# Moving a gated per-head branch out of the second sequence's banks and into both first layers

**Trace summary.** How to read it: one execution, slowest core, us unless ns; L and a number is a source line. 1 busy time by engine, 2 the same in 40 slices (tenths; PEclk the granted TensorE clock), 3 DMA queues, 4 the chain that set the end, 5 groups by cost and what they waited for, 6 DMA issues and landing times.

```text
span 215.0 us, 4220 instructions; the slowest of 8 cores (211.7 to 215.0 us)
## 1 busy us (share of the span) xinstructions
PE 184.4 (86%) x1564; PEld 154.6 (72%) x1564; DVE 140.0 (65%) x439; ACT 124.2 (58%) x279; POOL 62.3 (29%) x73
## 2 busy tenths in 40 slices
PE   3748598976989987799988797888999999999994
PEld 3624378555667865687766596767999999999994
DVE  2346957477765776647896344668769999944632
ACT  3246355673478765677863666358835663859550
POOL 0453269932040053240316610101003005660000
PEclk9997889999999999999999969999999999999999
DMA  5999999000200002000000039000000000000001
GB/s 98 317 281 353 313 356 280 12 3 0 49 3 0 0 3 50 0 3 0 6 0 0 3 95 327 21 0 2 3 2 0 3 0 2 3 0 3 0 0 49
DMA packets 5394, 14.19 MB, mean 66 GB/s; under 512 B 461, under 2 KB 3327, under 8 KB 4991
## 3 DMA queue, kind: packets, MB, share of 16 engines
q1 hardware_dynamic: 4655, 9.76, 15.0%
q0 software_dynamic: 432, 3.58, 4.8%
q10 hardware_dynamic: 288, 0.59, 1.4%
HBM read 12.60 MB, written 0.26 MB: 60 GB/s over the span
## 4 chain that ended last, share of the span: by engine, by line
PE 68%; DVE 15%; ACT 12%; issue 3%; DMA 1%; DVEq 0%; ACTq 0%
PE ps L914 58%; PE ps L921 5%; PE ps L917 5%; ACT bufC L529 3%; DVE bufB L626 2%; DVE ge L801 2%; DVE xn L667 2%; ACT bufA L496 1%; DMA ident<-in_ident 1%; DVE stats L653 1%; DVE qk_n L747 1%; ACT bufB L517 1%; ACT ge L552 1%; ACT bufB L499 1%; DVE newt L626 1%
## 5 line engine op out<-in xcount | busy, mean ns | idle before, releaser
L378 POOL TENSOR_TENSOR bufA<-bufB,tab_sin 128x512 f32<-128x512 f32 x16 | 23.1, 1457 | 47.8 <-DVE qk_n L748 24.5
L914 PE MATMUL ps<-m_w,qkT 128*128 128x128 f32 x256 | 31.2, 276 | 0.0
L586 ACT ACTIVATE qkT<-ps,small 128x256 f32<-128x256 f32 x64 | 25.4, 474 | 9.5 <-PE ps L914 9.4
L914 PEld LDWEIGHTS ps<-m_w,qkT 128*128 128x128 f32 x256 | 29.8, 192 | 0.2 <-ACT qkT L586 0.2
L914 PE MATMUL ps<-x_hi,m_w_hi 128*128 128x256 f32 x64 | 20.1, 314 | 0.0
L914 PE MATMUL ps<-x_hi,m_w_lo 128*128 128x256 f32 x64 | 18.0, 281 | 0.0
L914 PE MATMUL ps<-x_lo,m_w_hi 128*128 128x256 f32 x64 | 17.9, 280 | 0.0
L771 DVE TENSOR_REDUCE ssq<-ps 128x8 f32<-128x1024 f32 x8 | 9.8, 1220 | 11.8 <-PE ps L914 11.8
L917 PE MATMUL ps<-ident,bufB 128*128 128x128 f32 x104 | 14.9, 278 | 1.3 <-DVE bufB L626 1.3
L914 PEld LDWEIGHTS ps<-qkT 64*128 64x128 f32 (+1 forms) x256 | 12.2, 161 | 5.3 <-issue 3.4
L914 PE MATMUL ps<-qkT 64*64 64x64 f32 (+2 forms) x256 | 15.5, 271 | 0.0
(11 more groups left out here) (205 smaller groups left out, 428.6 us busy)
## 6 DMA issues: line engine op xcount, KB each, us to landing
m_w<-in_m_w SPq DMA_DIRECT2D x2, 2048.0 KB, 18.2
m_w_hi<-in_m_w POOLq DMA_DIRECT2D x1, 2048.0 KB, 23.1
vmix<-v SPq DMA_DIRECT2D x8, 130.0 KB, 6.2
qkT<-in_wqkv SPq DMA_DIRECT2D x1, 768.0 KB, 20.5
wqkv_hi<-in_wqkv POOLq DMA_DIRECT2D x1, 768.0 KB, 18.0
bufC<-in_w SPq DMA_DIRECT2D x1, 684.0 KB, 13.0
w_hi<-in_w POOLq DMA_DIRECT2D x1, 684.0 KB, 14.0
tables<-in_tables ACTq DMA_DIRECT2D x1, 512.0 KB, 7.3
```

Of the source, the lines that this page charges most:

```text
L378: return nc.gpsimd.tensor_tensor(bufA[:, j, hs].rearrange("p h (a n) -> p h a n", a=2), halves[:, :, ::-1], tab, ALU.mult)
L586: last = nc.scalar.activation(hbuf[:, s, a % 2, 2 * t + i, :], bank[:, 1 - t, S * i:S * (i + 1)], ACT.Relu, bias=m_b1[:, a, 2 * t + i:2 * ...
L914: return nc.tensor.matmul(out, a, b, start=start, stop=stop, skip_group_check=shared)
```

**Timings so far.**

- time, median of 3 runs: 217.32 us (216.24 to 217.84)
- the profiled execution, its own time: 216.76 us
- its span on the slowest core (core 6): 215.0 us
- spans of all cores: 211.7 to 215.0 us
- granted TensorE clock, mean, core 6: 0.976 (others 0.983 to 0.984)
- PE busy: 184.4 us (86%)
- DVE / ACT / POOL busy: 140.0 / 124.2 / 62.3 us
- chain that ended last: PE 68%, DVE 15%, ACT 12%, issue 3%, DMA 1%

**Computes.**

```python
# x: (16, 256, 128); every core has two of the 16 sequences
xn = layernorm(x)
x = x + fast(xn) + layers(xn)            # first half
xn = layernorm(x)
x = x + sparse_attention(xn) + mixture_of_8_experts(xn)

# fast(xn): S = 256 is one chunk, so only the first weights are used and keys and values drop out
q = l2_normalize(per_head(rms_norm(xn @ Wq.T) * q_norm))    # 4 heads of 32
o = W1[h] @ (silu(W0[h] @ q) * (W2[h] @ q))                # hidden 64 per head

# layers(xn), twice:
h = shift_token(x); q, k, v = split(h @ wqkv)              # 8 heads of 64
q, k = rotary(l2norm(q) * qs, l2norm(k) * ks)
x = x + local_attention(q, k, v) @ wo                      # window 64
h = layernorm(shift_token(x)) * lg + lb
a, g = split(h @ w1 + b1)                                  # 341 + 341
x = x + (a * gelu(g)) @ w2 + b2
```

**Patch.**

- The gated branch is cut in two strands of work. `fw_q`, `fw_norm` and `fw_unit` (strand `e`) make the normalised queries of both sequences, in one bank (bank 3 of `ps1`) and in `tables` instead of `bufA`.
- The rest, `fw_turn`, `fw_up`, `fw_act`, `fw_down`, is one strand for each sequence (`f`, `g`), in that sequence's own banks 1 to 3: turn and up after its attention output is turned, the tanh at the head of ScalarE's `gate` beat of layer 0 (where the bias and scale of the norm, `x_hi` and `hnT`, now stand behind it), the down product after the layer's gated product.
- The second sequence's `qk` waits no more for `res_ready`: its second tile waits for the query norms (`fwn_ready`). Layer 1's second tile of `qk` waits for its own sequence's `res_ready`. The hidden products of layer 0 wait for the branch's products on VectorE. The halves of the hidden layer have other banks.
- One table set for tanh and gelu is named where before each took its own.
- `w1` and `wqkv1` are staged in the place of `m_w2`; `m_w1` is loaded there when both are split; `m_w2` is loaded by GpSimd's queue after the last split. Only two splits stand ahead of the first layer's end in GpSimd's order (before: ten).
- All four orders are new.

```diff
-FAST_WEIGHTS = [("fw_q", 0, 0), ("fw_norm", 0, 0), ("fw_turn", 0, 0), ("fw_up", 0, 0), ("fw_act", 0, 0), ("fw_down", 0, 0)]
+FAST_QUERIES = [("fw_q", 0, 0), ("fw_norm", 0, 0), ("fw_unit", 0, 0)]
+FAST_WEIGHTS = [("fw_turn", 0, 0), ("fw_up", 0, 0), ("fw_act", 0, 0), ("fw_down", 0, 0)]
 
 
 
 SPLITS = ([("split_w1", l, h) for l in range(DEPTH) for h in range(2)] + [("split_qkv", DEPTH - 1, k) for k in range(3)]
           + [("split_up", e, 0) for e in range(EXPERTS)])
-
-
-STRANDS = {"a": (0, MAIN), "b": (1, MAIN), "f": (1, FAST_WEIGHTS), "p": (0, ATTENTION), "q": (1, ATTENTION),
+N_SPLITS = len(SPLITS)
+SPLITS = SPLITS + [("load_w2", 0, 0)]
+
+
+STRANDS = {"a": (0, MAIN), "b": (1, MAIN), "e": (1, FAST_QUERIES), "f": (0, FAST_WEIGHTS), "g": (1, FAST_WEIGHTS), "p": (0, ATTENTION), "q": (1, ATTENTION),
            "m": (0, MIXTURE), "n": (1, MIXTURE), "w": (0, SPLITS)}
 
 TURNS = {
-    "PE": "aaabbfaaaaaaaaaafffaaffbaabbbbbbaaaaaaaaaabbabbababaabbaaabbaaaabbaabbbbbbbaabababbaabbbaabbbbaabbaaaaaabbababbbabbaaabbabbabbbbpbpmmmmmbmmbmmmbbbmmmmbmbmqqmmmnnnnmmmnnnmnnnnmmmnnnmnnnnnmmmnnnnmnqqqqqqqqqqqqnnppppppppppppmmmnnnnnqqqqppppnpqpnnqmnabmnwwwwwwwwwwwwwww",
...
+    "PE": "aaaaaaaaabbbeaaaaaaaabbaabbbbbbaabbaaaaaaaffababaabbaffbbaabbaaaaaabbbbbgbbaagbababbaabggaabbaabbbbbbaaaaabbaabbabbabbaaabbabbabbbbpbpmmmmmbmmbmmmbbbmmmmbmbmmmqmmqnnnnmmmnnnnnnnmnnnnmmmnmmmnnnmnnnnmppppppppppppnnnnqqqqqqqqqqqqmmnnnppppnqqqqpqnnnpqmnabeemnwwwwwwwwwwwwwwww",
...
-    "Pool": "aaaaaaaaaaaawwwwwwwwwwbbbbbbbbaaaaaaaaaaaaaaaaabbbbaaaaaaaaaaaaabbbbbbbbbbbbbbbbbwwbbbbbbbbbbbbbaaaaaaaaaaaaaaaaawwwaaaaabbbbbbbbbbbbbbbbbbbbbbpppppppppppqppppqqqqqqqqqqqqqqaabbffffffpppppqqqqqmmmmmmmmmmmmmmmmmmmmmmmmmmmmmmmmmmmmnnnnnnnnnnnnnnnnnnnnnnnnnnnnnnnnnnnn",
...
+    "Pool": "aaaaaaaaaaaabbbbwwbbbbbbbbaaaaaaaaaaaaaaaaawwwwwaaaaaaaaaaaaabbbbbbbbbbbbbbbbbbbbbbbbbbbbbbwaaaaaaaaaaaaaaaaawwwwwwwwaaaaabbbbbbbbbbbbbbbbbbbbbbpppppppppppppppqqqqqqqqqqqqqqqaabbeeeffffggggpppppqqqqqmmmmmmmmmmmmmmmmmmmmmmmmmmmmmmmmmmmmnnnnnnnnnnnnnnnnnnnnnnnnnnnnnnnnnnnn",
...
-        inA = bufA[:, TILES:NT].rearrange("p t a b -> p (t a b)")
-        q0, q0s = (inA[:, k * NT * P:(k + 1) * NT * P].rearrange("p (n d) -> p n d", n=NT) for k in range(2))
-        q0T = inA[:, 2 * NT * P:3 * NT * P].rearrange("p (s n) -> p s n", s=SLOTS)
-        th = inB[:, 1, 0:2 * NT * P].rearrange("p (s a n) -> p s a n", s=SLOTS, a=2)
-
-
-
-        w1 = inC[:, 1, 0:DEPTH * 2 * HALF].rearrange("p (l n) -> p l n", l=DEPTH)
-        wqkv1 = qkT[:, 1].rearrange("p c n -> p (c n)")[:, 0:3 * INNER]
+        q0, q0s = (tables[:, k * NT * P:(k + 1) * NT * P].rearrange("p (n d) -> p n d", n=NT) for k in range(2))
+        q0T = yT
+        th = tables[:, 0:2 * NT * P].rearrange("p (s a n) -> p s a n", s=SLOTS, a=2)
+
+
+
+        staged = m_w2[:].rearrange("p e c n -> p (e c n)")
+        w1 = staged[:, 0:DEPTH * 2 * HALF].rearrange("p (l n) -> p l n", l=DEPTH)
+        wqkv1 = staged[:, DEPTH * 2 * HALF:DEPTH * 2 * HALF + 3 * INNER]
         m_w1 = m_w2[:].rearrange("p e c n -> p e (c n)")
...
-        psf = ps[1]
...
             load("wqkv1", wqkv1, w["wqkv"][1])
-            load("m_w1", m_w1, w["m_w1"])
-            load("m_b2", m_b2[:], w["m_b2"])
 
...
-            mix_values(1, 0)
-            sp.wait_ge(weights_split, len(SPLITS))
-            load("m_w2", m_w2[:], w["m_w2"])
-            mix_values(1, 1)
+            sp.wait_ge(weights_split, SPLITS.index(("split_up", 0, 0)))
+            load("m_w1", m_w1, w["m_w1"])
+            load("m_b2", m_b2[:], w["m_b2"])
+            for s in slots:
+                mix_values(1, s)
...
+                if name == "load_w2":
+                    pool.wait_ge(weights_split, N_SPLITS)
+                    nc.gpsimd.dma_start(m_w2[:], w["m_w2"]).then_inc(loaded["m_w2"], 16)
...
-                    for u in slots:
-                        act.wait_ge(g["qT0_done"], u + 1)
-                        nc.scalar.copy(q0T[:, u, :], psf[:, 2 * u, 0:S]).then_inc(g["qT0_ready"], 1)
-                if name == "fw_up":
-                    for u in slots:
-                        act.wait_ge(g["gu_done"], u + 1)
-                        for i in range(2):
-                            last = nc.scalar.activation(th[:, u, i, :], psf[:, 2 * u + i, 0:S], ACT.Tanh, scale=0.5)
-                        last.then_inc(g["th_ready"], 1)
-                    nc.scalar.preload_act_table_set(LN_EXP)
+                    act.wait_ge(g["qT0_done"], s + 1)
+                    nc.scalar.copy(q0T[:, s, :], bank[:, 1, 0:S]).then_inc(g["qT0_ready"], 1)
...
                 if name == "turn":
-                    if (s, a, t) == (1, 0, 0):
-
-                        act.wait_ge(weights_split, SPLITS.index(("split_qkv", DEPTH - 1, 2)) + 1)
                     act.wait_ge(gs["qkT_done"][s], unit(a, t))
...
-                if name == "ln_out":
+                if name == "gate" and a == 0:
+
+                    nc.scalar.preload_act_table_set(GELU_TANH)
+                    act.wait_ge(g["gu_done"], s + 1)
+                    for i in range(2):
+                        nc.scalar.activation(th[:, s, i, :], bank[:, 1 + i, 0:S], ACT.Tanh, scale=0.5).then_inc(g["th_ready"], 1)
+                if name == ("gate" if a == 0 else "ln_out"):
                     act.wait_ge(loaded["small"], 16)
                     act.wait_ge(gs["mlp_product"][s], product(a, "hnT"))
...
-                        src = bank[0:n, 1, c * S:(c + 1) * S] if c < 2 else bank[0:n, 2, 0:S]
+                        src = bank[0:n, 3, c * S:(c + 1) * S] if c < 2 else bank[0:n, 1, 0:S]
...
-                if name == "fw_turn":
+                if name == "fw_unit":
...
                 if name == "fw_act":
 
-                    for u in slots:
-                        dve.wait_ge(g["th_ready"], u + 1)
-                        for i in range(2):
-                            last = nc.vector.scalar_tensor_tensor(th[:, u, i], th[:, u, i], 1.0, psf[:, 2 * u + i, 0:S], ALU.add, ALU.mult)
-                        link(last)
-                        for i in range(2):
-                            last = nc.vector.scalar_tensor_tensor(th[:, u, i], th[:, u, i], 0.5, psf[:, 2 * u + i, S:2 * S], ALU.mult, ALU.mult)
-                        last.then_inc(g["hid_ready"], 1)
+                    opened = []
+                    for i in range(2):
+                        dve.wait_ge(g["th_ready"], 2 * s + i + 1)
+                        opened.append(linked(nc.vector.scalar_tensor_tensor(th[:, s, i], th[:, s, i], 1.0, bank[:, 1 + i, 0:S], ALU.add, ALU.mult)))
+                    for i in range(2):
+                        dve.wait_ge(dve_link, opened[i])
+                        nc.vector.scalar_tensor_tensor(th[:, s, i], th[:, s, i], 0.5, bank[:, 1 + i, S:2 * S], ALU.mult, ALU.mult
+                                                       ).then_inc(g["hid_ready"], 1)
                 if name == "fw_down":
-                    for u in slots:
-                        dve.wait_ge(g["o0_done"], u + 1)
-                        us = slice(TILES * u, TILES * (u + 1))
-                        vt(res[:, us], psf[:, 2 * u + 1, 0:S].rearrange("p (t n) -> p t n", t=TILES), x0[:, us], ALU.add
-                           ).then_inc(g["res_ready"], 1)
+                    dve.wait_ge(g["o0_done"], s + 1)
+                    vt(res[:, js], bank[:, 3, 0:S].rearrange("p (t n) -> p t n", t=TILES), x0[:, js], ALU.add).then_inc(g["res_ready"], 1)
                 if name == "norm":
-                    if (s, a, t) == (1, 0, 0):
-
-                        dve.wait_ge(weights_split, SPLITS.index(("split_w1", DEPTH - 1, 1)) + 1)
                     dve.wait_ge(gs["qk_sq"][s], unit(a, t))
...
                     for u in slots:
                         pe.wait_ge(g["xT_ready"], u + 1)
                         for i in tiles:
-                            last = mm(psf[:, 2 * u + 1, tok(i)], xT[:, u, tok(i)], fw_q)
+                            last = mm(ps[1][:, 3, S * u + P * i:S * u + P * (i + 1)], xT[:, u, tok(i)], fw_q)
                         last.then_inc(g["q0_done"], 1)
                 if name == "fw_turn":
-                    for u in slots:
-                        pe.wait_ge(g["qn0_ready"], u + 1)
-                        for i in tiles:
-                            last = turn(psf[:, 2 * u, tok(i)], q0s[:, TILES * u + i])
-                        last.then_inc(g["qT0_done"], 1)
+                    pe.wait_ge(g["qn0_ready"], SLOTS)
+                    pe.wait_ge(gs["o_ready"][s], unit(0, 0))
+                    for i in tiles:
+                        last = turn(bank[:, 1, tok(i)], q0s[:, TILES * s + i])
+                    last.then_inc(g["qT0_done"], 1)
                 if name == "fw_up":
-                    for u in slots:
-                        pe.wait_ge(g["qT0_ready"], u + 1)
+                    pe.wait_ge(g["qT0_ready"], s + 1)
+                    pe.wait_ge(gs["oT_ready"][s], unit(0, 1))
```

(61 more changed lines are left out.)

**Estimate beforehand.** The prediction took TensorE (PE) to bound the kernel, 184.4 of 215.0 us busy, with only idle time to fill. Its sum was 217.3 - 4.6 - 1.7 + 1.5 = 212.5 us, range 208.5 to 217.0.

**Effect.** Change in run time: +4.6%.

The changed kernel takes 228.06 us (226.38 to 229.02) beside 216.79 us for the kernel before: a ratio of 1.0455, 95% interval 1.0369 to 1.0542. It is slower, and the time lies above the range that was given.

What follows compares the result with a forecast made beforehand.

Steps and rivals of the forecast that it cites:

- TensorE's work stays the same in sum: Whole kernel: TensorE (PE), 184.4 of 215.0 us busy, keeps the same work, so the gain is only idle time filled.
- The branch's 3.95 us of products and 0.61 us of wait: Gate, up and down products leave a busy stretch for idle time where layers turn to their hidden part: 4.6 us gained.
- 1.7 us more of early idle time: Between 10 and 30 us, 1.7 of 6.7 us idle gets filled; the rest waits on VectorE.
- the forecast's net of 4.8: Whole kernel: the gains of 4.6 and 1.7 us less the added 1.5 us.
- Tanh, VectorE's products and the moved splits and loads: Ahead of x_hi, the hidden products and layer 1's qk, plus a last load some 5 us later: 1.5 us charged.
- The strongest way to a slower kernel: Hidden products held 2 us per sequence, layer 1's qk 2 us, waits returning: about 220 us; slower by over 1% given 0.11.

**Why the prediction was wrong.**

**The main cause of the slowdown is TensorE's clock, and what brought it down is an order, not the moved branch.** The changed kernel lets TensorE run the first sequence's two qk and its v with no pause behind the first qk, from 9.65 us on; in the profiled execution the granted clock of all eight cores falls to 0.81 at about 14 us and stays there, but for stretches at 0.50, until about 173 us. With the second sequence's first transposes put back between the two qk, which gives back a pause (1.52 us on the slowest core, 0.19 to 1.96 us over the eight), and all else of the change kept, the kernel took 208.94 us at clocks of 0.975 to 1.000 instead of 228.06 us. The reverse holds too: in the kernel before, with only the order of these first products changed so that the pause goes, the time went from 217.39 to 233.04 us. And in three executions of the changed kernel itself the two cores that kept their clock had spans of 204.8 to 206.5 us beside 220.0 to 226.9 us for the rest. The two slowest cores' profiles, the changed one and the one with the pause, show where the time between them lies: 204.9 against 181.4 us of busy time for the same products, 23.5 us, less 4.7 us of idle time (20.2 against 24.9): 18.8 us, which is the whole difference of the spans (225.1 and 206.3 us).

Point by point:

- *TensorE's work stays the same in sum, so the change can only fill idle time.* This is the step that failed. The work in products stayed the same and its time did not: 184.4 us became 204.9. Each term of the sum was taken at the clock of the kernel before, 0.976, and the changed kernel ran at 0.838. Idle time went down by 10.4 us, 30.6 to 20.2, but with the pause put back only to 24.9 us; the slower products probably hide the rest of the waits.
- *The branch's 3.95 us of products and 0.61 us of wait leave the early stretch and are filled in later (4.6 us), and 1.7 us more of early idle time is filled.* The direction was right. With the pause put back the kernel gained 8.4 us (217.39 to 208.94), where the sum said 4.8. The spans of the slowest cores split this: of 8.7 us (215.0 to 206.3), 5.7 are idle time of TensorE (30.6 to 24.9), not far from the forecast's net of 4.8, and 3.0 are less busy time for the same products (184.4 to 181.4), which the sum had at nothing. Part of that lies where the old pause was. In the kernel before, the granted clock falls to 0.50 behind the pause of 3.16 us, and the eight products of the branch's queries take 1.07 + 1.22 us there; with the shorter pause they take 1.05 us. The 0.83 of the clock between 10 and 30 us stood in the rows of before and was not priced. GpSimd's `x_lo` of the first sequence's first layer is a mark of how far a kernel has come, since nothing else holds it up. It stands at 61.81 us before, at 54.60 us with the pause put back, at 58.39 us in the change as made. First two rows with the pause put back, then one of the kernel before:

```profile
54.60 0.64 POOL L412 TENSOR_TENSOR x_lo<-hnT,x_hi 128x256 fp32r<-128x256 f32 x1 [9.60 <-ACT hnT L545]
...
129.14 0.39 POOL L416 CAST x_hi<-yT 128x256 fp32r<-128x256 f32 x1 [3.04 <-ACT yT L564]
```

```profile
137.40 0.40 POOL L411 CAST x_hi<-yT 128x256 fp32r<-128x256 f32 x1 [12.80 <-ACT yT L563]
```

  The second line, the same split at the start of the second half, stood at 137.40 us before. So 7.2 us are won by the first hidden part and 8.3 us by the end of the layers. At the second of these marks the changed kernel is at 144.98 us: all that it had won is lost by then, and 7.6 us more.
- *Tanh, VectorE's products and the moved splits and loads cost about 1.5 us.* The size was about right, the place only in part. With the pause put back TensorE waits once for VectorE's products of the branch and once for ScalarE's copy of its queries (us in total, times, longest), 1.3 us together:

```profile
PE ps L909 <- DVE tables L735: 0.8, 1, 0.8
PE ps L909 <- ACT yT L491: 0.5, 1, 0.5
```

  The splits and loads cost nothing that shows: TensorE's waits name GpSimd nowhere, nor any load of the experts' weights. The last load was issued at 125.50 us (124.63 before), ahead of the first split of the experts' input at 129.14 us, and seven splits of the experts' weights stood in front of it where before there were three.
- *The strongest way to a slower kernel: tanh and VectorE's products hold up the hidden products, and the splits hold layer 1, 220 us.* Not what happened: these waits came to 1.3 us, and the kernel with them but with its clock is faster than the one before. The rival that should have had a chance was that a denser TensorE meets a lower clock. TensorE's 3.16 us of idle time at about 12 us, which the new order closes, stood in the timeline of before and counted only as part of the time to be won; nothing in those rows says that the clock would pay for it.

The Trainium skill's page "TensorE: Matmul & The Clock Gate" tells in its Part 1 of a peak-current limiter that takes a die to 13/16 of the clock (81.2%) within about 5 to 20 us of a third core's start on dense matmuls. The level in the rows, 0.81, and the time of the fall, some 10 us after TensorE's first product, agree with it. The page also has it that the limiter holds while the load lasts and takes the whole die; here the measurement decides otherwise: the clock came back at 172 to 175 us while TensorE was busy for 2.00 of 2.00 us and stayed at 1.00 to the end, and in several executions a pair of cores kept the full clock while the other two cores of its die had 0.84 or so. By that rule every kernel here, with TensorE busy for over 80% of the time on all cores, should fall (if that counts as dense) in every execution; the one with the pause fell in none of four, and the kernel before in one of the seven timed beside it (240.13 us, cores 6 and 7 at 0.81).

What stays open: how much work by TensorE, and in what time, it takes. Ten records of 512 columns in one run fell in one kernel and not in another; with a wait alone put in (1.59 to 2.09 us of pause in the profiled execution, in which no core fell) the clock still fell on two cores in half of the executions; with a pause of 0.19 us on one core it did not fall; half of the warm-up moved the fall to about 21 us; without any it did not come, in one execution. Cores keep or lose the clock in pairs, and nothing here says what picks the pair. Nor is 160 us always all: in the one execution of the kernel before that took 240.13 us, two cores had a mean of 0.81 over their whole 237 and 238 us, lower than the 0.84 that one fall of 160 us leaves in the other kernels. The changed kernel was not timed again beside the experiments, only the kernel before was. Whether the cores have to do it at the same moment, and what the load of the other engines and transfers adds, wasn't tried. That it is a matter of current is the page's reading; no run here shows it.

**What to carry to other kernels.**

Before a sum of filled gaps is believed, ask what the granted clock will be when they are filled: here an order that leaves out a pause of 1.5 to 3 us at the start cost 16 to 19 us, spread over 160 us, far from where the cause stands. When a profile comes back slower with less idle time and more busy time for the same instruction counts, look at the row of the clock first, find the moment of the fall, and undo what is new just ahead of it. In this kernel the place to leave a pause was the early run of wide products behind the warm-up; whether another kernel has its place there would have to be tried. The kernel with the pause and all of the change is 3.8% faster than the one before.

**What the runs showed of the hardware that was not expected.**

- A granted clock of 0.81 that lasted some 160 us whatever TensorE did in it: from 13.2 to 14.5 us until 172 to 175 us in the changed kernel, from about 21 until about 182 us with half of the warm-up, from about 15 until about 175 us in the kernel before with its pause closed.
- Cores kept or lost the clock in pairs. In the kernel before with its pause closed, cores 2 and 3 had 0.969 and 0.976 beside 0.840 to 0.849 on the six others; with half of the warm-up cores 6 and 7 had 1.000 and 0.981.
- The low level of TensorE's clock comes on top, also while TensorE is busy throughout. With the pause put back, core 5:

```profile
28.00:32.00 4.00, 3.16 (x46) 2.22 (x49) 1.34 (x3) 3.97 (x11) 3.06 (x3) 0.91 0.66 207
32.00:36.00 4.00, 4.00 (x13) 1.71 (x14) 3.38 (x6) 0.02 (x1) 0.23 (x1) 0.50 0.04 15
```

  It comes after a stretch in which TensorE ran many small products with gaps (3.16 us of 4.00 in 46 of them), and the 4.00 us behind it are all busy at half the clock.
